# First expert products of two mixture-of-experts stages: weights as stationary operand, tokens moving

**Profiler page.** How to read it: one execution, slowest core, us unless ns; L and a number is a source line. 1 busy time by engine, 2 the same in 40 slices (tenths; PEclk the granted TensorE clock), 3 DMA queues, 4 the chain that set the end, 5 groups by cost and what they waited for, 6 DMA issues and landing times.

```text
span 1420.5 us, 31978 instructions
## 1 busy us (share of the span) xinstructions
PE 1206.9 (85%) x12580; PEld 765.2 (54%) x12581; DVE 792.4 (56%) x1627; ACT 618.7 (44%) x1078; POOL 294.3 (21%) x329
## 2 busy tenths in 40 slices
PE   6697887979999898879689899879989869999982
PEld 3454554635555555656355555455555535666661
DVE  2776868565666522534557566567565653333335
ACT  3454544435555434433335455535445433333330
POOL 1202112002212140230512112012135206005006
PEclk9899999879999977999689999989999979999995
DMA  7000000040000010121500000000000002112112
GB/s 265 17 1 1 0 1 0 1 174 20 2 2 2 2 38 8 53 79 41 200 3 19 2 19 19 18 2 3 19 30 25 14 15 67 44 44 74 44 37 88
DMA packets 38059, 53.07 MB, mean 37 GB/s; under 512 B 4368, under 2 KB 32016, under 8 KB 36528
## 3 DMA queue, kind: packets, MB, share of 16 engines
q1 hardware_dynamic: 33328, 41.85, 8.6%
q0 software_dynamic: 4608, 9.45, 2.2%
HBM read 34.01 MB, written 17.27 MB: 36 GB/s over the span
## 4 chain that ended last, share of the span: by engine, by line
PE 66%; DVE 16%; ACT 7%; issue 5%; POOL 4%; DMA 2%; DVEq 0%; SPq 0%; POOLq 0%; ACTq 0%
PE ps L706 34%; PE ps L1067 6%; PE ps L1240 3%; PE ps L1057 3%; PE ps L1119 3%; DVE big L2102 2%; POOL big L630 2%; PE ps L784 2%; PE ps L774 2%; ACT big L1278 2%; PE ps L1237 2%; PE ps L980 2%; PE ps L977 1%; PE ps L963 1%; PE ps L991 1%
## 5 line engine op out<-in xcount | busy, mean ns | idle before, releaser
L706 PE MATMUL ps<-big 16*64 16x64 f32 (+6 forms) x4608 | 324.1, 313 | 34.3 <-ACT big L1278 8.8
L706 PEld LDWEIGHTS ps<-big 16*64 16x64 f32 (+4 forms) x4608 | 168.2, 154 | 135.3 <-issue 89.4
L706 PE MATMUL ps<-big,cst 128*128 128x376 f32 (+3 forms) x400 | 163.1, 534 | 51.5 <-ACT big L1366 21.9
L706 PEld LDWEIGHTS ps<-big,cst 128*128 128x128 f32 x400 | 74.6, 208 | 110.9 <-ACT big L1366 31.2
L1552 DVE TENSOR_REDUCE big<-ps 128x2 f32<-128x742 f32 (+1 forms) x96 | 88.6, 928 | 49.3 <-PE ps L706 37.1
L1278 ACT ACTIVATE big<-ps 128x744 f32<-128x744 f32 (+1 forms) x96 | 75.5, 787 | 92.7 <-PE ps L706 91.7
L1067 PE MATMUL ps<-big 128*128 x832 | 112.1, 278 | 4.1 <-ACT big L1436 2.2
L630 POOL DMA_INDIRECT big<-slot_y,slot_no x72 | 68.1, 945 | 224.0 <-DMA slot_y<-big 203.2
L2102 DVE TENSOR_TENSOR big<-ps,cst 128x768 f32<-128x768 f32 x64 | 58.3, 953 | 97.7 <-PE ps L706 97.7
L706 PE MATMUL ps<-big,lay 128*128 128x376 f32 x256 | 98.1, 518 | 13.5 <-DVE big L2123 7.9
L1067 PEld LDWEIGHTS ps<-big 128*128 128x128 f32 x832 | 102.7, 194 | 5.6 <-issue 5.6
(11 more groups left out here) (228 smaller groups left out, 2079.6 us busy)
## 6 DMA issues: line engine op xcount, KB each, us to landing
big<-slot_x SPq DMA_DIRECT2D x26, 256.0 KB
slot_y<-big SPq DMA_DIRECT2D x26, 256.0 KB
lay<-in_lay SPq DMA_DIRECT2D x8, 581.0 KB, 3.8
slot_x<-h_all SPq DMA_DIRECT2D x4, 1024.0 KB, 13.1
big<-in_w SPq DMA_DIRECT2D x2, 2048.0 KB, 10.7
big<-in_xcol SPq DMA_DIRECT2D x8, 289.8 KB
big<-in_b SPq DMA_DIRECT2D x1, 2048.0 KB, 17.0
big<-in_wa SPq DMA_DIRECT2D x1, 2048.0 KB, 7.6
```

The source lines that it names most:

```text
L706: return mm(out, w, x, start=True, stop=True)
```

**Starting point.**

- time, median of 3 runs: 1424.29 us (1423.46 to 1424.98)
- profiled execution: its time, its span: 1422.33 us, 1420.5 us
- PE busy: 1206.9 us (85%)
- DVE busy: 792.4 us (56%)
- ACT busy: 618.7 us (44%)
- stage 0, first to last second product (L1067): 557 to 672 us
- stage 1, 1200 to 1360 us: PE busy, granted clock: 20.00 of each 20.00 us, 1.00
- stage 1, last start of a second product: 1381.4 us

**Reference program.**

```python
def _L0_ffn_ref(...):                       # the expert part; one expert for each token
    ...
    hid = jax.nn.gelu(jnp.einsum('nd,edf->enf', t, W1) + b1[:, None, :])
    out_all = jnp.einsum('enf,efd->end', hid, W2) + b2[:, None, :]
    ...

def _L1_ffn_ref(x, Wg, W, V, W2):           # two experts for each token
    ...
    for e in range(n_experts):
        h = jax.nn.silu(jnp.einsum('bsd,df->bsf', x, W[e])) * jnp.einsum('bsd,df->bsf', x, V[e])
        y = y + gw[..., e:e + 1] * jnp.einsum('bsf,fd->bsd', h, W2[e])
    return y
```

**Change tried.** ScalarE copies the first weights of the tile's expert into a buffer of two tiles, one tile ahead (128 x 512 in stage 0, 128 x 1024 in stage 1). Each 128x128 part of this copy is then the stationary operand, and the turned tokens (128 columns) move. The hidden values come out with F on the partitions: the four turns of the hidden values on PE and ScalarE's copy of them are gone, and the second product takes the hidden values as they are, one step earlier. The bias of stage 0 is loaded as one value for each partition and part, by a transfer with 4 bytes in a piece, in place of a broadcast table of 2 MB, and is spread over the columns when it is added. Some semaphores are shared under new names, which is left out below.

```diff
+        b1t = sb("b1t", E * FCH)
...
+        def w_up(k, i, f):
+            return wup[:, k % 2 * 2 + i, f * P:(f + 1) * P]
...
-            sp.dma_start(ffn[2], b1_d).then_inc(sem("ffn0_loaded"), 16)
+            sp.dma_start(b1t.rearrange("p (e f) -> p e f", e=E), b1_d[0, :, :].rearrange("e (f p) -> p e f", p=P),
+                         allow_slow_non_contiguous=True)\
+                .then_inc(sem("ffn0_loaded"), 16)
...
 # PE, body(s, k)
-                        e = pe.value_load(tile_expert[0:1, bass.ds(s, 1)], min_val=0, max_val=E - 1)
+                        pe.wait_ge(sem("w_kept"), base + s + 1)
                         pe.wait_ge(sem("xt_kept"), base + s + 1)
                         if there(s - 2, n_tiles):
                             pe.wait_ge(sem("a_read"), base + s - 1)
-                        up = lambda w: w[:, bass.ds(e, 1), :].rearrange("p e f -> p (e f)")
-                        project(ps[k % 2][:, :], xt[:, k % 4, :], up(ffn[0])).then_inc(sem("a_sum"), 1)
+                        for f in range(FCH):
+                            last = project(ps[k % 2][:, f * P:(f + 1) * P], w_up(k, 0, f), xt[:, k % 4, :])
+                        last.then_inc(sem("a_sum"), 1)
                         if stage == 1:
...
-                            project(ps[2 + k % 2][:, :], xt[:, k % 4, :], up(ffn[1])).then_inc(sem("b_sum"), 1)
+                            for f in range(FCH):
+                                last = project(ps[2 + k % 2][:, f * P:(f + 1) * P], w_up(k, 1, f), xt[:, k % 4, :])
+                            last.then_inc(sem("b_sum"), 1)
                     if there(s + 1, n_tiles):
                         turn_in(s + 1, (k + 1) % 8)
                     if there(s - 2, n_tiles):
                         u = (k - 2) % 4
+                        e = pe.value_load(tile_expert[0:1, bass.ds(s - 2, 1)], min_val=0, max_val=E - 1)
                         pe.wait_ge(sem("hid"), base + s - 1)
+                        if there(s - 3, n_tiles):
+                            pe.wait_ge(sem("y_kept"), base + s - 2)
                         for f in range(FCH):
-                            last = nc.tensor.transpose(ps[4 + u % 2][:, f * P:(f + 1) * P],
-                                                       hid[:, u, f * P:(f + 1) * P], K("ident"))
-                        last.then_inc(sem("hid_turned"), 1)
-                    if there(s - 3, n_tiles):
...
-                            last = mm(ps[7][:, 0:P], hidt[:, u, f * P:(f + 1) * P],
+                            last = mm(ps[7][:, 0:P], hid[:, u, f * P:(f + 1) * P],
                                       ffn[1 + stage][:, bass.ds(e, 1), f * P:(f + 1) * P].rearrange("p e f -> p (e f)"),
                                       start=(f == 0), stop=(f == FCH - 1))
                         last.then_inc(sem("y_sum"), 1)
...
 # ACT, experts(stage)
+                act.wait_ge(sem(f"ffn{stage}_loaded"), (64, 48)[stage])
+                act.wait_ge(sem("slots"), (1, 4)[stage])
+                weights = big[:, FFN:FFN + (1 + stage) * EF].rearrange("p (i e f) -> p i e f", e=E, f=FCH * P)
+
+                def keep_weights(s, k):
+                    e = act.value_load(tile_expert[0:1, bass.ds(s, 1)], min_val=0, max_val=E - 1)
+                    if there(s - 2, n_tiles):
+                        act.wait_ge(sem("b_sum" if stage else "a_sum"), s - 1)
+                    go(wup[:, k % 2 * 2:k % 2 * 2 + 1 + stage, :], weights[:, :, bass.ds(e, 1), :].rearrange("p i e f -> p i (e f)"),
+                       ACT.Copy).then_inc(sem("w_kept"), 1)
+
                 def body(s, k):
+                    if isinstance(s, int) and s == 0:
+                        keep_weights(0, 0)
+                    if stage == 0 and isinstance(s, int) and s == B0 - 1:
+                        act.wait_ge(sem("slots"), 2)
+                    if there(s + 1, n_tiles):
+                        keep_weights(s + 1, k + 1)
                     if there(s, n_tiles):
...
-                    if there(s - 2, n_tiles):
-                        u = (k - 2) % 4
-                        act.wait_ge(sem("hid_turned"), base + s - 1)
-                        go(hidt[:, u, :], ps[4 + u % 2][:, :], ACT.Copy).then_inc(sem("hidt_kept"), 1)
...
 # DVE, body(s, k)
                         dve.wait_ge(sem("a_sum"), base + s + 1)
-                        tt(acts[:, k % 4, :], ps[k % 2][:, :], ffn[2][:, bass.ds(e, 1), :].rearrange("p e f -> p (e f)"),
+                        tt(acts[:, k % 4, :].rearrange("p (f t) -> p f t", f=FCH), ps[k % 2].rearrange("p (f t) -> p f t", f=FCH),
+                           spread(b1t.rearrange("p (e f) -> p e f", e=E)[:, bass.ds(e, 1), :].rearrange("p e f -> p (e f)"), P),
                            ALU.add).then_inc(sem("a_read"), 1)
```

More of the change, by code:

```diff
@@ L330, in audio_tower @@
         for name, w in (("x", 8 * P), ("y", N1 * P), ("back", 2 * TT * P), ("xt", 4 * P), ("act", 4 * 512), ("hid", 4 * 512),
-                        ("hidt", 4 * 512), ("mix", 4 * P)):
+                        ("wup", 4 * 512), ("mix", 4 * P)):
             cf.add(name, w)
@@ L352, in audio_tower @@
         xs, ys, fetched = f_buf("x", P), f_buf("y", P), f_buf("back", P)
-        xt, acts, hid, hidt, mix = f_buf("xt", P), f_buf("act", 512), f_buf("hid", 512), f_buf("hidt", 512), f_buf("mix", P)
+        xt, acts, hid, wup, mix = f_buf("xt", P), f_buf("act", 512), f_buf("hid", 512), f_buf("wup", 512), f_buf("mix", P)
         out_all = big[:, ROWS:ROWS + SEQ * NT].rearrange("p (n t) -> p n t", t=NT)
@@ L433, in edge @@
         def edge(what, g, p, i):
-            return 2 * EDGES.index((what.split("_")[0], g, p)) + i + 1
+            return SEQ + 2 * EDGES.index((what.split("_")[0], g, p)) + i + 1
         def lane_parts():
@@ L824, in softmax_part @@
                         pe.wait_ge(sem("values"), n - 1)
-                    project(bank2(what, n)[:, 0:T], K("mean"), h3[:, n, 0:T]).then_inc(sem("n4_mean"), 1)
+                    project(bank2(what, n)[:, 0:T], K("mean"), h3[:, n, 0:T]).then_inc(sem("norm_sum"), 1)
                 elif what == "var":
@@ L841, in softmax_part @@
                     if n >= 2:
-                        pe.wait_ge(sem("n5_rstd"), 2 * (n - 2) + 1)
+                        pe.wait_ge(sem("norm_rstd"), 2 * (n - 2) + 1)
                     elif n == 1:
@@ L868, in softmax_part @@
                 elif what == "var5":
-                    pe.wait_ge(sem("n5_sq"), n + 1)
+                    pe.wait_ge(sem("norm_sq"), n + 1)
                     if n + 3 < SEQ:
@@ L872, in softmax_part @@
                         pe.wait_ge(sem("queries_odd"), n + 4)
-                    project(bank2(what, n)[:, 0:T], K("mean"), s_buf("sq5")[:, 0:T]).then_inc(sem("n5_var"), 1)
+                    project(bank2(what, n)[:, 0:T], K("mean"), s_buf("sq5")[:, 0:T]).then_inc(sem("norm_var"), 1)
                 elif what == "turn":
@@ L891, in softmax_part @@
                 elif what == "place":
-                    pe.wait_ge(sem("n5_rstd"), 2 * SEQ - 1)
+                    pe.wait_ge(sem("norm_rstd"), 2 * SEQ - 1)
                     place(2, 2, slice(TT // 2, TT))
@@ L1075, in body @@
                             pe.wait_ge(sem("slots"), 2)
-                steps(pe, n_tiles, 3, body, (B0, 4)[stage])
+                steps(pe, n_tiles, 2, body, (B0, 4)[stage])
                 with pe.Fori(0, 2) as i:
@@ L1131, in _ @@
                                 pe.wait_ge(sem("rows_kept"), 2 + SEQ + n4(g - 1, l))
-                            project(bank1(l, 0)[:, 0:NT], K("center"), frames(g, p, i)).then_inc(sem("n69_xc"), 1)
+                            project(bank1(l, 0)[:, 0:NT], K("center"), frames(g, p, i)).then_inc(sem("norm_sum"), 1)
                         else:
                             pe.wait_ge(sem("h_lin"), n4(g, l))
-                            project(bank1(l, 0)[:, 0:NT], K("center"), frames(g, p, i)).then_inc(sem("n69_xc"), 1)
+                            project(bank1(l, 0)[:, 0:NT], K("center"), frames(g, p, i)).then_inc(sem("norm_sum"), 1)
                     continue
@@ L1142, in _ @@
                             pe.wait_ge(sem("shifts"), 1)
-                        pe.wait_ge(sem("n69_sq"), edge(what, g, p, i))
-                        project(bank1(l, 1)[:, 0:NT], K("mean"), l_buf(l, "r0")[:, 0:NT]).then_inc(sem("n69_var"), 1)
+                        pe.wait_ge(sem("norm_sq"), edge(what, g, p, i))
+                        project(bank1(l, 1)[:, 0:NT], K("mean"), l_buf(l, "r0")[:, 0:NT]).then_inc(sem("norm_var"), 1)
                     continue
@@ L1215, in _ @@
                         mm(bank1(l, 0)[:, 0:NT], K("center"), l_buf(l, "x")[:, 0:NT], start=True, stop=False)
-                        mm(bank1(l, 0)[:, 0:NT], CL.of(w, "wo"), l_buf(l, "r1")[:, 0:NT], start=False, stop=True)                            .then_inc(sem("n78_xc"), 1)
```

(41 more changed lines are left out.)

**Estimate beforehand.** PE was taken to bound stage 1, a loop over the bias add stage 0. Stage 1 gives 23 us, stage 0 costs 1 us, the tails give 2 us: 24 us less, 1400 us, between 1391 and 1409 us.

**Effect.** New time over old: 0.9771, so faster.

The changed kernel takes 1392.57 us (median of 4 runs, 1391.77 to 1393.32), the kernel before 1424.63 us beside it: a ratio of 0.9771 with a 95% interval of 0.9751 to 0.9791, or 32 us less. The forecast was 1400 us, between 1391 and 1409 us; the measured time lies near its lower end.

A forecast was written before the change was run, and what follows sets the result against it.

The forecast's parts named there:

- Stage 1, forecast 23 us: Stage 1 expert tiles: PE has no gap, so a tile falls from 3.15 to about 2.79 us, 23 us over 64 tiles.
- ACT's copies of the weights, forecast 1.1 us and hidden: Stage 1: copying 1,024 columns takes 1.1 us, with the silu below 2 us, and runs a tile ahead.
- The tails, forecast 1.2 us less in each stage: End of each expert stage: a turn and a copy fall away, about 1.2 us each, 2 us together.
- Stage 0, forecast next to nothing: Stage 0 tiles: a 2.32 us loop over the bias add sets them, turns lie beside it; 1 us longer over 40 tiles.
- The transfer of the bias, forecast off the path: Stage 0 bias load: the transfer comes early and is off the path, with no time counted for it.
- The stated way to a slower kernel: First products: copied-weight loads do not hide, 0.14 us a pass, kernel near 1430 us; chance of slower 0.05.

**Why the prediction was right in its direction, and where it was not.**

The main cause of the 32 us is stage 1, which is bounded by PE: its tiles start every 2.79 us in place of 3.15 us, and from first to last silu the 64 tiles take 176.2 us in place of 198 to 199 us. The rest, 9.5 us, comes from stage 0. The forecast was 24 us less, so it was short by 8 us, and these lie in stage 0; its range, 9 us to either side, was wide enough to hold the miss.

**Stage 1, forecast 23 us: right.** The step was that the sixteen narrow passes of the first products, 128 columns each, with their own weight loads would go at the pace of the second product (0.111 us a pass), so that PE would lose the 0.43 us that the turns of the hidden values took in each tile and gain 0.06 us. Measured: 1.79 us for the sixteen passes against 1.72 us for the four wide ones, and a period 0.36 us shorter. With the change in stage 1 alone the stage took 22.9 us less from end to end. The loads hide: PE's weight loads rose from 132.4 us of 198.3 us to 174.7 us of 176.2 us in that stretch, and PE's matmuls stayed busy for over 99% in both. These are the windows over the tiles of stage 1 (window, length, busy us of PE, PEld, DVE, ACT, POOL, then granted clock, DMA share, GB/s), before:

```profile
1176.00:1374.30 198.30, 197.28 (x1040) 132.35 (x1040) 73.44 (x186) 74.06 (x125) 44.19 (x47) 1.00 0.18 53
```

and after:

```profile
1169.50:1345.70 176.20, 175.29 (x1561) 174.71 (x1560) 73.73 (x187) 103.14 (x125) 43.05 (x46) 0.99 0.21 61
```

The Trainium skill, "Perfetto Trace Analysis", section "Identifying the Most-Contended Engine", says that matmul busy time is a poor measure of how close PE is to its limit, and names the share of weight loads as one of the better ones. The trace agrees: matmuls cover over 99% of the stretch before and after, while the share that weight loads cover went from 67% to 99%.

**ACT's copies of the weights, forecast 1.1 us and hidden: right for the steady tiles.** The copy of 1,024 columns took 1.06 us and ran a tile ahead. The sum left out the start: the first product of stage 1 now waits for the first copy, and the first silu comes 4.2 us after the expert table in place of 2.8 us. Nor do the copies hide everywhere in stage 0: in its first half ACT also works on the softmax, and two products started only when the copy behind that work was done, 1.0 and 0.9 us after their tokens (at 555.86 and 558.91 us).

**The tails, forecast 1.2 us less in each stage: too small.** The tail of a stage runs from the bias add (stage 0) or the silu (stage 1) of its last tile to its last y; it was to lose a turn and a copy. The tails became 2.2 and 2.1 us shorter. With the turns alone put back in stage 0 its tail grew by 0.8 us only. For the other 1.4 us there remain ACT's copy, the handing over to it and back, and the step more that the old pipeline had; they were not tried apart.

**Stage 0, forecast next to nothing: this step failed.** It said that a loop of product, bias add, token copy and next product sets the tiles, 2.32 us, and that the turns lie in PE's time beside it and cost nothing. In fact PE set the tiles. In the kernel before, one tile's product starts at 599.12 and the next at 601.44; between them PE does the turn of the tokens (L1035), the turns of the hidden values (L1057) and the second product (L1067), and DVE copies the next tokens (L1895). Timeline, before:

```profile
600.00 0.27 PE L1035 MATMUL ps<-cst,big 128*128 128x128 f32 x1
...
600.11 0.60 PE L1057 MATMUL ps<-cst,big 128*128 128x128 f32 x4
...
600.55 1.06 PE L1067 MATMUL ps<-big 128*128 x8
600.93 0.28 DVE L1895 COPY big<-ps 128x128 f32<-128x128 f32 x1
```

From start to start PE takes 0.88 + 0.11 + 0.44 + 0.89 = 2.32 us, the whole period, without a gap. The tokens lay ready at 601.21, 0.23 us ahead of the product; in the changed kernel, where PE does have a gap, a product starts 0.10 us after its tokens. So the loop alone would have closed after about 2.19 us (an estimate from these two). The change made the loop a little longer, as forecast, and it now sets the regular tiles, at 2.27 us. With the turns alone put back into the changed kernel PE sets the tile again, 1.00 (product and turn of the tokens) + 0.44 (turns) + 0.89 (second product) = 2.33 us without a gap, and the first half (first bias add to the sending of the second half's tokens) and the second half (bias add of tile 20 to that of tile 39) grew by 1.5 us each.

The forecast also took one tile of the first half for all forty. In the second half a tile took 2.57 us on average before, not 2.32: with no slack on PE, any hold-up on it came through. One hold-up was not in the forecast at all: PE read the number of the tile's expert from memory between the second product of one tile and the first product of the next, in order, for 0.30 us and up to 0.71 us. With this read alone put back into the changed kernel the second half went from 43.9 to 46.7 us; the first half did not move. With read and turns both back, the two halves regained 4.8 of the 8.0 us that the change took. What carries the other 3.2 us was not isolated.

**The transfer of the bias, forecast off the path: nothing speaks against it.** The first bias add came 546.7 us after the start in the changed kernel, and 550.1 and 544.5 us in two profiles of the kernel before.

The stated way to a slower kernel, weight loads that do not hide, did not come: 0.112 us a pass, as in the second product.

**What to carry to other kernels.**

- Where PE is the limit and an operand is turned only because the last product put it out the wrong way round, swapping stationary and moving operand removes the turn at nearly the price of the product itself, as long as a row of the same shape in the same trace shows that weight loads keep pace.
- When the spacings of one engine's instructions add up to the whole period, that engine sets it, even where a loop through other engines can be drawn around the same period. What tells them apart is when the operand lay ready: here 0.23 us before the product, against 0.10 us where the loop does set the tile. Take the mean over the tiles of the stage, too, not one clean tile.
- A register read inside an engine's program is work in its order of instructions, though the profile's busy time does not count it. The sign is a product that starts well after its operand is there, with "issue" as what ended the wait.

**What the runs showed of the hardware that was not expected.**

- A weight load of 128 x 128 float32 shows 0.19 us in the trace, yet loads followed one another every 0.11 to 0.12 us for a whole stage (1,560 loads in 176.2 us), each beside the matmul before it. The Trainium skill, "TensorE: Matmul & The Clock Gate", section "LDWEIGHTS (loading the stationary operand)", gives columns divided by 1.2 in ns, an estimate of 107 ns for 128 columns. The spacing is close to that, the duration of one record is not.
- The read of one number into PE's register took 297 to 712 ns, with a median of 304 ns, for the same instruction.
- The untouched layers took 481 to 492 us over eight profiles, with 54 to 69 us of them at half clock: the shortest had the least, the longest nearly the most, though not all in order (68 us at 488 us). Two profiles should be compared by stretches, and a stretch with its time at half clock.
